# Attention inside a transformer layer: neighbouring query blocks in one unit, the two heads' score matmuls side by side, maxima turned by VectorE, nine value groups

**Profiler page.** The page is one execution under the profiler, slowest core; times in us unless marked ns, Lnnn a source line. Parts: engine busy times, 40 slices in busy tenths (PEclk is TensorE's granted clock), DMA queues, the critical chain, the costliest instruction groups (busy, mean ns, idle before and its releaser), DMA issues.

```text
span 1224.2 us, 23896 instructions
## 1 busy us (share of the span) xinstructions
PE 1151.5 (94%) x8577; PEld 833.3 (68%) x8577; DVE 755.3 (62%) x1106; ACT 508.8 (42%) x919; POOL 111.5 (9%) x215
## 2 busy tenths in 40 slices
PE   7999879999999999999998989999999999999996
PEld 5788646555555555555555568888888888887885
DVE  6555575767677767776777365565656475647445
ACT  4222114666666666666666442233222223132220
POOL 1236300000000000000000010100001000100001
PEclk9999856999999999999999989999999999999999
DMA  7676843333333323333355421001200120000000
GB/s 248 203 236 207 245 128 94 71 71 71 69 66 64 66 60 57 70 70 70 78 156 164 155 77 44 1 1 52 86 1 1 52 78 9 1 1 35 0 0 34
DMA packets 56814, 97.62 MB, mean 80 GB/s; under 512 B 5056, under 2 KB 22976, under 8 KB 56768
## 3 DMA queue, kind: packets, MB, share of 16 engines
q1 hardware_dynamic: 56768, 97.02, 29.4%
HBM read 58.46 MB, written 38.01 MB: 79 GB/s over the span
## 4 chain that ended last, share of the span: by engine, by line
PE 84%; DVE 10%; ACT 2%; DMA 2%; issue 1%; POOL 1%; SPq 0%; POOLq 0%; DVEq 0%; ACTq 0%
PE psum L1110 48%; PE psum L1216 13%; PE psum L1194 8%; PE psum L1163 8%; DVE row_max L892 7%; PE psum L1170 2%; PE psum L1199 2%; ACT probs L723 2%; PE psum L1197 1%; PE psum L1178 1%; DMA qk_parts<-rot_lo 1%; PE psum L1309 1%; DVE res L1004 0%; DMA x_raw<-xT 0%; DVE x_lo L824 0%
## 5 line engine op out<-in xcount | busy, mean ns | idle before, releaser
L892 DVE TENSOR_REDUCE row_max<-psum 128x2 f32<-128x1024 f32 (+3 forms) x384 | 355.2, 956 | 164.4 <-PE psum L1170 120.0
L723 ACT ACTIVATE probs<-psum 128x512 f32<-128x512 f32 x576 | 306.4, 597 | 226.4 <-PE psum L1194 129.0
L1194 PE MATMUL psum<-q_st,k_st 50*128 50x128 f32 (+3 forms) x960 | 203.1, 385 | 6.5 <-ACT probs L723 6.2
L1163 PE MATMUL psum<-k_st,q_st 48*128 48x512 f32 (+3 forms) x768 | 176.8, 426 | 20.3 <-DVE row_max L892 20.0
L1216 PE MATMUL psum<-probs,v_pair 128*32 128x384 f32 (+3 forms) x1920 | 175.7, 438 | 0.2 <-ACT probs L723 0.2
L1163 PEld LDWEIGHTS psum<-k_st,q_st 48*128 48x128 f32 x768 | 90.5, 194 | 122.5 <-DVE row_max L892 66.4
L1194 PEld LDWEIGHTS psum<-q_st,k_st 50*128 50x128 f32 x960 | 124.5, 191 | 22.8 <-ACT probs L723 15.0
L987 DVE TENSOR_TENSOR hid<-psum,hid 128x512 f32<-128x512 f32 x56 | 38.7, 691 | 152.3 <-PE psum L1110 152.3
L774 ACT ACTIVATE hid<-psum 128x512 f32<-128x512 f32 x56 | 33.5, 598 | 206.8 <-PE psum L1110 189.0
L1199 PE MATMUL psum<-hide_q,pick 64*128 64x128 bf16 x512 | 89.0, 220 | 0.0
L1110 PE MATMUL psum<-nx_hi,u_hi 128*128 128x512 f32 x224 | 87.4, 390 | 1.6 <-DVE hid L987 1.6
(11 more groups left out here) (115 smaller groups left out, 1684.1 us busy)
## 6 DMA issues: line engine op xcount, KB each, us to landing
qk_parts<-rot_hi SPq DMA_DIRECT2D x32, 512.0 KB, 5.1
q_st<-qk_parts SPq DMA_DIRECT2D x64, 192.0 KB, 4.3
k_st<-qk_parts SPq DMA_DIRECT2D x64, 192.0 KB, 4.6
qk_parts<-rot_lo SPq DMA_DIRECT2D x16, 512.0 KB, 5.6
attn_raw<-o_sb SPq DMA_DIRECT2D x64, 128.0 KB, 2.5
recip<-sum_recip SPq DMA_DIRECT2D x16, 256.0 KB
attn<-attn_raw SPq DMA_DIRECT2D x16, 256.0 KB
res<-x SPq DMA_DIRECT2D x4, 1024.0 KB, 5.7
```

The source lines that it names most:

```text
L723: nc.scalar.activation(probs[:, n, :], st_ps[n % ST_RING], ACT.Exp, scale=SCALE)\
L892: nc.vector.tensor_reduce(row_max[j % 2][:, c, :, qb:qb + 1], max_ps[(j + e) % MAX_SETS][:, :, 0:w], AX.X, ALU.max).then_inc(max_taken, 1)
L1163: mm = nc.tensor.matmul(to[:, h, 0:w], q_st[s][rows, qb * P:(qb + 1) * P], k_st[s][rows, c * BLK:c * BLK + w], start=True, stop=c != qb // 4)
L1194: mm = nc.tensor.matmul(to.rearrange("k (q x) -> k q x", x=P), k_st[s][rows, kb * P:(kb + 1) * P], queries, start=True, stop=q0 != kb)
```

**Timings so far.**

| | before |
|---|---|
| median of 3 runs | 1227.62 us (1227.55 to 1231.42) |
| profiled execution | 1225.97 us, span 1224.2 us |
| busy share of the span | PE 94%, PEld 68%, DVE 62%, ACT 42%, POOL 9% |
| 250 to 350 us, in attention | PE 93%, DVE 71%, ACT 63%, granted clock 1.00 |
| one VectorE reduction of 1024, 768, 512, 256 elements | 1223, 954, 693, 421 ns; 6, 2, 2 and 2 of them a step |
| one ScalarE exponential of 512 | 598 ns, 18 a step |

**Reference program.**

```python
scores = jnp.einsum('bqhd,bkhd->bhqk', xq, xk) * scale
causal = jnp.tril(jnp.ones((T, T), dtype=bool))
scores = jnp.where(causal[None, None], scores, NEG_INF)
probs = jax.nn.softmax(scores.astype(jnp.float32), axis=-1).astype(xq.dtype)
out = jnp.einsum('bhqk,bkhd->bqhd', probs, xv).reshape(B, T, C)
return out @ wo.T
```

**Modification.** The units of transposed scores are cut anew: a unit's queries are neighbouring blocks, contiguous in q, and key block and query blocks are combined so that at most three units have two parts. A score unit is issued for both heads at once, each matmul of one head followed by that of the other, masks too; it waits until both of its PSUM banks are free. Values split each unit by parity at the matmul (blocks `first::2`), and every unit is a group of its own: nine groups, the first three in their own step and six one step later. The order of max units (m), score units (s) and value groups (p) is given by a string. The maxima are turned by a VectorE 32x32 transpose from SBUF to SBUF in place of TensorE, PSUM and copy, and eight transfers of a quarter of the size replace two. ScalarE copies the output out after 12 exponentials of a step, not 4.

```diff
 MAX_UNITS = [(qb, c, min(BLK, (qb + 1) * P - c * BLK)) for qb in reversed(range(QB))
              for c in reversed(range(qb // 4 + 1))]
 TURN_AT = 4
-EVENTS = len(MAX_UNITS) + 1
+EVENTS = len(MAX_UNITS)
 MAX_SETS = 2
 ST_UNITS = [
     ((0, 0, 4),),
-    ((0, 1, 4),),
-    ((5, 6, 1), (1, 2, 3)),
+    ((0, 4, 4),),
     ((1, 1, 4),),
-    ((6, 6, 1), (2, 2, 3)),
-    ((6, 7, 1), (2, 3, 3)),
-    ((4, 4, 2), (3, 4, 2)),
-    ((7, 7, 1), (3, 3, 3)),
-    ((5, 5, 2), (4, 5, 2)),
+    ((2, 2, 4),),
+    ((3, 3, 4),),
+    ((4, 4, 4),),
+    ((7, 7, 1), (1, 5, 3)),
+    ((6, 6, 2), (2, 6, 2)),
+    ((5, 5, 3), (3, 7, 1)),
 ]
 HEAD_UNITS = len(ST_UNITS)
 UNITS = 2 * HEAD_UNITS
 ST_RING, P_RING = 3, UNITS
 assert sum(n for unit in ST_UNITS for _, _, n in unit) == QB * (QB + 1) // 2
-assert UNITS % ST_RING == 0 and EVENTS == 13
-PV_GROUPS = ((0, 1), (2, 3), (4, 5), (6, 7), (8,))
+assert UNITS % ST_RING == 0 and EVENTS % MAX_SETS == 0
+PV_GROUPS = tuple((own,) for own in range(HEAD_UNITS))
 PV_STEP = len(PV_GROUPS)
-PV_BEHIND = {3: 0, 5: 1, 7: 2}
-PV_NEXT = {0: 3, 1: 4}
+COPY_AT = 12
+ORDER, PV_LATE = "mspmsmpsmpmspmsmppsmmspmspmsmp", 6
+assert ORDER.count("m") == EVENTS and ORDER.count("s") == HEAD_UNITS and ORDER.count("p") == PV_STEP
+LAST_OF = [max((own, part) for own, unit in enumerate(ST_UNITS) for part, (_, q0, n) in enumerate(unit)
+               if q0 % 2 == p or n > 1) for p in range(2)]
...
         v_pair = [b(f"v_pair{r}", [P, QB, 2, 2 * HD]) for r in range(2)]
         row_max = [b(f"row_max{r}", [P, 2, 2, QB]) for r in range(2)]
         neg_max = b("neg_max", [P, 2, QB])
-        m_parts = b("m_parts", [P, P], F32R)
-        m_rows = [b(f"m_rows{r}", [32, P]) for r in range(2)]
+        m_parts = b("m_parts", [P, 32], F32R)
+        m_turn = [b(f"m_turn{r}", [P, 32]) for r in range(2)]
         pick = b("pick", [P, 2, P], BF16)
         hide_k = b("hide_k", [P, P + HALF_P], BF16)
         hide_q = b("hide_q", [P, HALF_P + P], BF16)
...
             def place_maxima(t, j):
-                sp.wait_ge(max_taken, (t + 1) * EVENTS + (0 if isinstance(t, int) and t == STEPS - 1 else TURN_AT) + 1)
+                sp.wait_ge(m_turned, t + 1)
                 for h in range(2):
                     rows = plain(q_st[j % SLOTS][h * HALF_P + DATA:h * HALF_P + STACK, :])
-                    sp.dma_start(rows.rearrange("a (q x) -> a q x", x=P), m_rows[j % 2][h * 16:h * 16 + 16, :])\
-                        .then_inc(m_in[j % SLOTS], 16)
+                    rows = rows.rearrange("a (q g x) -> a q g x", g=4, x=32)
+                    for g in range(4):
+                        sp.dma_start(rows[:, :, g, :], m_turn[j % 2][g * 32 + h * 16:g * 32 + h * 16 + 16, :])\
+                            .then_inc(m_in[j % SLOTS], 16)
             def store_output(t, j):
...
             def negated(t, j):
-                own, parts = row_max[j % 2], m_parts[:, 0:32].rearrange("p (h a q) -> p h a q", h=2, a=2)
+                own, parts = row_max[j % 2], m_parts[:].rearrange("p (h a q) -> p h a q", h=2, a=2)
                 pool.wait_ge(max_joined, t + 1)
-                at_least(pool, max_taken, t * EVENTS + TURN_AT + 1)
+                at_least(pool, m_turned, t)
                 pool.sem_inc(pool_waited, 1)
                 nc.gpsimd.tensor_scalar(neg_max[:], own[:, 0], -1.0, None, ALU.mult).then_inc(m_done, 1)
                 pool.wait_ge(m_done, t * 3 + 1)
...
                 nc.scalar.copy(o_sb[r][:], o_ps).then_inc(o_copied, 1)
             def step(t, j):
-                exps(t, range(0, 4))
+                exps(t, range(0, COPY_AT))
                 if not (isinstance(t, int) and t == 0):
                     output(t, j)
-                exps(t, range(4, UNITS))
+                exps(t, range(COPY_AT, UNITS))
             for_steps(act, step)
             output(STEPS, STEPS)
...
                 dve.wait_ge(sums_in, 16 * (b_ + 1))
                 nc.vector.reciprocal(sums, sums).then_inc(recip_done, 1)
-            def turned(t, j, e):
-                dve.wait_ge(max_scores, (t + 1) * EVENTS + e + 1)
+            def turned(t, j):
+                dve.wait_ge(m_done, (t + 1) * 3)
                 if isinstance(t, int):
-                    at_least(dve, m_in[(j - 2) % SLOTS], (t - 2) // SLOTS * 32 + 32 if t >= 2 else 0)
+                    at_least(dve, m_in[(j - 2) % SLOTS], (t - 2) // SLOTS * 128 + 128 if t >= 2 else 0)
                 else:
-                    dve.wait_ge(m_in[(j - 2) % SLOTS], (t - j) * 8 + (j - 2) // SLOTS * 32 + 32)
-                nc.vector.tensor_copy(m_rows[j % 2][:], max_ps[(j + 1 + e) % MAX_SETS][0:32, 0, 0:P])\
-                    .then_inc(max_taken, 1)
+                    dve.wait_ge(m_in[(j - 2) % SLOTS], (t - j) * 32 + (j - 2) // SLOTS * 128 + 128)
+                nc.vector.transpose(m_turn[j % 2][:], plain(m_parts[:])).then_inc(m_turned, 1)
             def join(t, j):
@@ -881,17 +890,15 @@
                 nc.vector.tensor_tensor(late[:, 0], late[:, 0], late[:, 1], ALU.max).then_inc(max_joined, 1)
             def step(t, j):
-                e = 0
-                for qb, c, w in MAX_UNITS:
-                    if e == 1 and not (isinstance(t, int) and t == 0):
+                behind = not (isinstance(t, int) and t == 0)
+                for e, (qb, c, w) in enumerate(MAX_UNITS):
+                    if e == 1 and behind:
                         join(t - 1, j - 1)
-                    if e == TURN_AT:
-                        turned(t - 1, j - 1, e)
-                        e += 1
+                    if e == TURN_AT and behind:
+                        turned(t - 1, j - 1)
                     dve.wait_ge(max_scores, t * EVENTS + e + 1)
-                    nc.vector.tensor_reduce(row_max[j % 2][:, c, :, qb:qb + 1], max_ps[(j + e) % MAX_SETS][:, :, 0:w],
+                    nc.vector.tensor_reduce(row_max[j % 2][:, c, :, qb:qb + 1], max_ps[e % MAX_SETS][:, :, 0:w],
                                             AX.X, ALU.max).then_inc(max_taken, 1)
-                    e += 1
             for t in range(SLOTS):
                 step(t, t)
...
             def max_scores_of(t, j, e):
                 s = j % SLOTS
-                qb, c, w = MAX_UNITS[e - (e > TURN_AT)]
-                to = max_ps[(j + e) % MAX_SETS]
+                qb, c, w = MAX_UNITS[e]
+                to = max_ps[e % MAX_SETS]
                 at_least(pe, max_taken, t * EVENTS + e + 1 - MAX_SETS)
                 for h in range(2):
                     rows = slice(h * HALF_P, h * HALF_P + DATA)
@@ -1171,39 +1178,35 @@
                                                   start=False, stop=part == 1)
                 mm.then_inc(max_scores, 1)
-            def turn_maxima(t, j, e):
-                at_least(pe, m_done, (t + 1) * 3)
-                at_least(pe, max_taken, (t + 1) * EVENTS + e + 1 - MAX_SETS)
-                nc.tensor.transpose(max_ps[(j + 1 + e) % MAX_SETS][:, 0, 0:P], plain(m_parts[:]), ident[:])\
-                    .then_inc(max_scores, 1)
-            def st_scores_of(t, j, n):
-                s = j % SLOTS
-                at_least(pe, exp_done, t * UNITS + n + 1 - ST_RING)
-                own, h = n // 2, n % 2
-                rows = slice(h * HALF_P, h * HALF_P + STACK)
-                half = slice(h * HALF_P, (h + 1) * HALF_P)
-                unit = ST_UNITS[own]
+            def st_scores_of(t, j, own):
+                s, unit = j % SLOTS, ST_UNITS[own]
+                at_least(pe, exp_done, t * UNITS + 2 * own + 2 - ST_RING)
                 for part, (kb, q0, blocks) in enumerate(unit):
-                    at = at_columns(unit, part)
-                    to = st_ps[n % ST_RING][:, at:at + blocks * P]
-                    queries = q_st[s][rows, :].rearrange("r (q p x) -> r p q x", p=2, x=P)
-                    queries = queries[:, q0 % 2, q0 // 2:q0 // 2 + blocks, :]
-                    mm = nc.tensor.matmul(to.rearrange("k (q x) -> k q x", x=P), k_st[s][rows, kb * P:(kb + 1) * P],
-                                          queries, start=True, stop=q0 != kb)
-                    if q0 == kb:
-                        nc.tensor.matmul(to[:, 0:HALF_P], pick[half, 0, :], hide_q[half, 0:HALF_P],
-                                         start=False, stop=False)
-                        mm = nc.tensor.matmul(to[:, 0:P], pick[half, 1, :], hide_q[half, HALF_P:],
-                                              start=False, stop=True)
-                mm.then_inc(st_scores, 1)
+                    at, cut = at_columns(unit, part), kb == q0
+                    to = [st_ps[(2 * own + h) % ST_RING][:, at:at + blocks * P] for h in range(2)]
+                    for h in range(2):
+                        rows = slice(h * HALF_P, h * HALF_P + STACK)
+                        mm = nc.tensor.matmul(to[h], k_st[s][rows, kb * P:(kb + 1) * P],
+                                              q_st[s][rows, q0 * P:(q0 + blocks) * P], start=True, stop=not cut)
```

(80 more changed lines are left out.)

**Estimate beforehand.** TensorE was taken to set the time of the steady attention steps, though not alone. Terms of -1.5, -0.3 and +0.5 us, counted as 1.2 us saved over 32 steps, 39 us, gave 1189 us, range 1160 to 1224.

**After the run.** Run time went up by 20.2%.

The changed kernel takes 1475.06 us (median of four runs, 1470.87 to 1482.09) against 1227.59 us before: ratio 1.2021, 95% interval 1.1959 to 1.2083. It is slower by 247.5 us, and the measured time lies 251 us above the range's upper end.

The account below looks back on a forecast made before the run.

Parts of the forecast that it names:

- the sum: Steady attention step: -1.5 - 0.3 + 0.5 = -1.3 us, counted as 1.2 us a step less, 39 us over 32 steps.
- the smaller transfers have a step of slack: Transfers of the turned maxima in a steady step: said to have a step of slack, with no time in the total.
- the waits for VectorE: Steady step: part of the gain turns into waits for VectorE, whose reductions still need about 11.5 us a step; not sized separately.
- Values: Value matmuls on TensorE: five groups, 5.0 us a step, become nine, 5.5 us, so 0.5 us more.
- A balanced group of eight instructions: Seven of the nine value groups: a bit over half of about 1.0 us, about 0.56 us each.
- Score units and their masks: Score units on TensorE: 5.5 us a step before, 9 units totalling about 4.0 us after, 1.5 us less.
- The turn on TensorE: TensorE's turn of the maxima goes: 0.33 us a step, and up to 0.45 us of wait for VectorE before it.
- ScalarE, its copy included: Steady step: part of the gain becomes waits for ScalarE, as both heads wait for their score banks together; no separate size.

**Why the prediction was wrong.**

Forecast was 1189 us, 3% faster, by a shorter TensorE program; the eight small transfers stood in the sum with nothing, and so did TensorE's clock. Measured was 1475 us, 20% slower.

**The main cause** is the order of one transfer queue, met by a late copy. SyncE's queue issued in the order of its program, in which the store of the attention output stands ahead of the placing of the maxima in every step: maxima turned at 518.5 us were issued from 525.97 us on, behind the store. The change moved the output copy that the store waits for from behind the 4th to behind the 12th exponential of a step. Behind it come 1.4 us of store issues, 5.4 us of maxima issues, eight instead of two, and 1.7 us until the last has landed; TensorE, which needs those maxima to begin the next step, sits idle 4.3 us a step and, in the step shown, runs the next 8 us at a granted clock of 0.50. With nothing but the two statements of that queue exchanged, the same kernel took 1177.4 us instead of 1475.1: 9.3 us a step over 32 steps, of which 4.3 us are the idle time. The other 5.0 us are the difference. That they are the clock is read from the granted clock, 0.67 to 0.76 in steady stretches before the exchange and 1.00 after: its mean of 0.71 from 300 to 600 us takes, as an estimate, up to 0.29 of a 24.0 us step, 7.0 us, and what of it falls into the idle time costs nothing. In no run was the attention's steady clock lower without a wait for transfers: from 300 to 600 us it was 1.00 in the kernel before, in the same with eight transfers, and with the order exchanged.

**The step that failed** is the sentence that "the smaller transfers have a step of slack", by which they were put at nothing. It did not follow what the queue has to do first: the queue stood 14.7 us in the mean before the store, waiting for the output copy, and only then issued the maxima. The change told of the late copy in a constant, and the queue's program stood in code that the change left alone; putting the two together gave the chain. Even counted from the moment at which VectorE turns the maxima, and with the queue's order exchanged, the slack was less than a step: 9.2 us, of which the eight transfers took about 7 (5.4 us of issues and an estimated 1.7 us of landing). Two runs show that both halves are needed. Cutting the transfers into eight in the kernel before, where the copy is early, changed nothing (1226.3 us, ratio 1.0002). With the late copy but two transfers the wait shrank to 0.56 us a step and the kernel took 1195.3 us, faster than before.

The constant is not the only thing that makes the copy late. The code has the copy wait for all values of the step before, and in the changed kernel six value groups instead of two fall into the next step. With the copy set after 8 exponentials in place of 12, ScalarE stood 2.3 us a step at the copy until those groups were done, TensorE waited 1.2 us a step for exponentials on top of 1.9 us for the maxima, and the kernel took 1314 to 1397 us.

**The clock was missing from the sum.** Even a right estimate of 4.3 us of idle time would have given about 1177 + 138 = 1315 us. The rest came at the lower clock, and it did not scale with the wait. With two transfers, 0.56 us of wait a step left the clock at 1.00. With half of the maxima ahead of the store, 1.65 us of wait a step came with a clock of 0.67 to 0.81 and 4.3 us a step beyond the wait. With the copy after 8 exponentials, waits of 1.9 us gave steps of 17 us at the full clock and of 20 us with a lowered stretch, in one execution. In the changed kernel, 4.3 us of wait gave 5.0 us beyond. In the trace of the changed kernel the clock was 0.50 from 510 to 518 us, behind a wait of 4.20 us. Behind a shorter wait it was otherwise: with half of the maxima ahead of the store, TensorE began again at 420.59 us, after 1.59 us, at the full clock, and the clock was 0.50 from 423 us on.

**The rest of the sum came near, in part by luck.** With the queue's order exchanged, the change is worth 4% over the kernel before (ratio 0.9608), 48 us where 39 had been forecast; a steady step went from 16.1 to 14.3 us, where -1.2 us had been counted. But the terms are others than those forecast: the scores gave far less, and the waits for VectorE, which were to eat up part of the gain, shrank and gave the largest part of it. By the chains of waits from 300 to 600 us (kernel before, then the changed kernel with the order exchanged, each share times its step), they are these; L1216 and L1223 are the values, L1163 with L1170 (before) and L1170 with L1177 (after) the max units and their masks, L1194 with L1197 and L1199 (before) and L1191 with L1200 (after) the score units and theirs, L892 and L900 VectorE's maxima, L723 and L733 the exponentials, L1178 the turn on TensorE, L745 ScalarE's copy:

```profile
by line: PE psum L1216 30.7%; PE psum L1163 18.6%; PE psum L1194 18.5%; DVE row_max L892 14.0%; PE psum L1170 5.0%; PE psum L1199 3.9%; ACT probs L723 3.6%; PE psum L1197 2.2%; PE psum L1178 2.1%; issue 1.5%
```

```profile
by line: PE psum L1223 37.5%; PE psum L1170 20.4%; PE psum L1191 18.5%; PE psum L1200 5.2%; PE psum L1177 4.8%; ACT probs L733 4.5%; issue 3.5%; ACT o_sb L745 3.4%; DVE row_max L900 0.7%; DVE recip L875 0.6%; ACTq L104 0.3%; ACTq L738 0.3%;
```

- Values: 30.7% of 16.1 = 4.9 us became 37.5% of 14.3 = 5.4 us, as forecast (5.0 to 5.5). A balanced group of eight instructions, for which about 0.56 us had been forecast, took 0.64 us at the full clock, and what came behind it began after 0.57 us (414.63 to 415.20 us in the kernel with the order exchanged).
- Score units and their masks: 24.6% of 16.1 = 4.0 us became 23.7% of 14.3 = 3.4 us. The forecast had 5.5 to 4.0 us of TensorE's time; on the chain only 0.6 us went. How far the chain's shares tell of the units alone is open, since score units overlap with the matmuls around them.
- VectorE's maxima: 2.3 us on the chain became 0.1 us. The forecast had part of the gain given back in waits for VectorE; instead that wait went almost wholly, and it is the largest term. Whether the turn's leaving PSUM or the new order of the units freed it was not isolated.
- The turn on TensorE: 0.3 us went, as forecast. The max units, which the forecast left alone, went from 3.8 to 3.6 us.
- ScalarE, its copy included: 0.6 us became 1.1 us, a small price forecast in words only.

**What to carry to other kernels.**

When a change moves the event that a transfer waits for, read the whole program of the queue that issues it: here what stood behind that wait in the same queue moved too, though its own data was long ready (turned at 518.5 us, issued from 525.97 us on). Put the transfers that the next step needs first, and stores that nobody waits for soon last. And price a wait in front of TensorE not by its length alone: here a wait of 4.3 us in every step came with 5.0 us more at a lower clock and one of 1.65 us with 4.3 us more, while one of 0.56 us left the clock at 1.00.

**What the runs showed of the hardware.**

- How long SyncE took to issue a transfer did not follow its bytes: 0.61 to 0.74 us for each of the eight of 2 KB, 0.67 to 0.74 us for one of the kernel before of 8 KB, 0.57 to 0.64 us for a store of 128 KB, and 0.32 us, the median, for a load of 192 KB (q_st from DRAM). So the count of issues, not the bytes, set the 5.4 us. What sets the issue times was not tried, and how fast the data of these transfers moved was not measured.
- The lower clock followed waits as short as 1.6 us when they came every step (half of the maxima ahead of the store), and did not always follow waits of 1.9 us (copy after 8 exponentials). In the first case TensorE was busy 45.61 of 50 us and still had a granted clock of 0.70; part of that busy time is the slower work itself: a balanced value group took 0.64 us at 421.53 us and 1.08 us at 423.61 us. What exactly decides between the levels stays open.
